# Order of the row maxima, and the place of two groups of transposes, in a causal attention kernel

### What is the reference?

```python
x = x + attention(layernorm(x) * gamma + beta)   # 4096 tokens, 256 wide, 16 heads of 16, causal
x = layernorm(x)
h = silu(x @ w1 * s1) * (x @ w2 * s2)            # 256 -> 1024
h = gelu(h @ h1 * s1h); h = gelu(h @ h2 * s2h)   # 1024 -> 1024, twice
out = layernorm(x + h @ w3 * s3)                 # 1024 -> 256
# attention: sim = q k^T / 4, masked above the diagonal, softmax(sim) @ v, all in fp32
```

### What does the change do?

Both orders hold the same units, and the same operations go into the list. From block 2 on, the units of a query tile are listed first for one pair of heads with all key chunks, then for the other. In each step the list had product, qk/v/maxT/acc work, second half of the step's units; now maxT and acc (but the very last acc ahead of the tail) stand behind the second half of the units. The lists of relays and of banks are worked out anew from the list.

```diff
 def maxima_of(B):
     if B < INTRO_QK:
         return [(i, c, p) for p in range(2) for i in range(TI) for c in range(B % NJ + 1)]
-    return [(i, c, p) for i in range(TI) for c in range(B % NJ + 1) for p in range(2)]
+    return [(i, c, p) for i in range(TI) for p in range(2) for c in range(B % NJ + 1)]
...
-        after, last = {}, {}
+        after, turns, last = {}, {}, {}
...
         for B in range(1, NB):
-            after.setdefault(START[B] - MAX_AHEAD + 1, []).append(("maxT", B))
+            turns.setdefault(START[B] - MAX_AHEAD + 1, []).append(("maxT", B))
...
             if B >= 2:
-                after.setdefault(START[B] - MAX_AHEAD + 1, []).append(("acc", B - 2))
+                turns.setdefault(START[B] - MAX_AHEAD + 1, []).append(("acc", B - 2))
                 last.setdefault(START[B] - MAX_AHEAD + 2, []).append(("out", B - 2))
...
-            self.ops += after.get(s, []) + units[half:] + last.get(s, [])
+            self.ops += after.get(s, []) + units[half:] + turns.get(s, []) + last.get(s, [])
```

### Where does the old version spend its time?

How to read it: one execution, slowest core, us unless ns; L and a number is a source line. 1 busy time by engine, 2 the same in 40 slices (tenths; PEclk the granted TensorE clock), 3 DMA queues, 4 the chain that set the end, 5 groups by cost and what they waited for, 6 DMA issues and landing times. The chain is left out here.

```text
span 2294.0 us, 40146 instructions
## 1 busy us (share of the span) xinstructions
PE 2268.6 (99%) x15394; PEld 1399.7 (61%) x15394; DVE 1738.2 (76%) x3768; ACT 1604.3 (70%) x3038; POOL 201.6 (9%) x237
## 2 busy tenths in 40 slices
PE   8999999999999999999999999999999999999998
PEld 4555555555555556555555555554588888888887
DVE  8999998988989897888879898996435544554543
ACT  4677887888999887888888899999723333332332
POOL 3211100011000102000010201001100000000000
PEclk9999999999999999999999999999999999999999
DMA  3110001100000200000020000205500000000000
GB/s 101 31 26 19 1 19 42 36 19 20 19 20 1 59 19 20 19 20 19 1 56 19 20 20 19 77 1 184 157 9 10 1 10 10 10 1 10 10 1 19
DMA packets 40035, 66.47 MB, mean 29 GB/s; under 512 B 9377, under 2 KB 19489, under 8 KB 38433
## 3 DMA queue, kind: packets, MB, share of 16 engines
q1 hardware_dynamic: 35136, 52.35, 8.2%
q0 software_dynamic: 4704, 11.53, 1.7%
HBM read 28.20 MB, written 4.19 MB: 14 GB/s over the span
## 5 line engine op out<-in xcount | busy, mean ns | idle before, releaser
L719 ACT ACTIVATE PR<-bank 128x512 f32<-128x512 f32 (+1 forms) x2176 | 1096.4, 591 | 74.6 <-PE bank L1066 68.3
L809 DVE TENSOR_REDUCE pm<-bank 128x1 f32<-128x512 f32 x1471 | 943.2, 682 | 145.9 <-PE bank L1040 124.8
L1083 PE MATMUL bank<-PR,V 128*17 128x512 f32 (+3 forms) x4608 | 553.2, 562 | 0.3 <-POOL PR L617 0.3
L1465 PE MATMUL bank<-e_hid,e_h_sb 128*128 128x512 f32 x2048 | 466.3, 389 | 0.0
L1061 PE MATMUL bank<-MR,ones 64*128 64x512 f32 (+3 forms) x2304 | 462.2, 383 | 1.4 <-DVE pm L809 0.2
L1465 PEld LDWEIGHTS bank<-e_hid,e_h_sb 128*128 128x128 f32 x2048 | 383.8, 188 | 81.2 <-DVE e_hid L1328 1.4
L1280 ACT ACTIVATE e_tmp<-bank,scales 128x512 f32<-128x512 f32 x128 | 88.3, 690 | 330.3 <-PE bank L1465 330.1
L1061 PEld LDWEIGHTS bank<-MR,ones 64*128 64x128 f32 x2304 | 236.5, 185 | 73.1 <-ACT PR L719 35.6
L812 DVE CUSTOM_DVE_ANT_0 bank<-bank,below 128x256 f32<-128x256 f32 (+3 forms) x512 | 237.0, 519 | 26.5 <-PE bank L1040 25.0
L1040 PE MATMUL bank<-KA,QX 64*128 64x512 f32 (+2 forms) x992 | 241.3, 441 | 3.1 <-ACT qk_sb L687 0.3
L1407 DVE CAST e_hid<-e_tmp 128x512 fp32r<-128x512 f32 x128 | 54.3, 424 | 245.8 <-ACT e_tmp L1280 245.8
(11 more groups left out here) (139 smaller groups left out, 1744.1 us busy)
## 6 DMA issues: line engine op xcount, KB each, us to landing
xnT<-in_h_dram SPq DMA_DIRECT2D x8, 1024.0 KB, 4.9
KA<-qk_hi SPq DMA_DIRECT2D x88, 64.0 KB, 2.2
KA<-qk_lo SPq DMA_DIRECT2D x88, 64.0 KB, 2.2
QX<-qk_hi SPq DMA_DIRECT2D x80, 64.0 KB, 2.2
QX<-qk_lo SPq DMA_DIRECT2D x80, 64.0 KB, 2.2
xres<-in_x_dram SPq DMA_DIRECT2D x8, 512.0 KB, 8.0
e_h_sb<-in_h_dram POOLq DMA_DIRECT2D x2, 2048.0 KB, 10.9
e_h_sb<-in_h_dram POOLq DMA_DIRECT2D x1, 4096.0 KB, 23.6
```

The costliest lines, as they stand in the source:

```text
L719: act.activation(PR[:, s % NPB, h, off:QB], ring_bank("score", s, h)[:, off:QB], ACT.Exp).then_inc(exp_done, 1)
L809: dve.reduce_max(pm[:, B % 2, i, a, p, 1 + c:2 + c], bank[:, :], AX.X).then_inc(mx_done, 1)
L1083: last = pe.matmul(ACC[32 * h:32 * h + VW, q:QB], V[:, v_tile(B, tile), GH * (B // NJ % 2) + h, :], PR[:, s % NPB, h, at:at + QB - q], sta ...
L1465: last = pe.matmul(RING[(4 + n) % NR][:, :], w[:, c, P * o:P * (o + 1)], hid[:, (T + layer) % 2, part, c, :], start=(c == 0 and part == 0) ...
```

### How fast was the old version?

| what | value |
|---|---|
| time, median of 3 runs | 2297.11 us (2296.6 to 2297.12) |
| profiled execution, its own time | 2295.67 us |
| span of its trace | 2294.0 us |
| TensorE busy (PE) | 2268.6 us, 99% |
| VectorE busy (DVE) | 1738.2 us, 76% |
| ScalarE busy (ACT) | 1604.3 us, 70% |
| granted TensorE clock | 0.998 |
| exponentials (L719) | 2176, mean 591 ns |
| copies: relay (L704), maxima (L710), sums (L735) | mean 599, 598 and 395 ns |
| maxima (L809), (L804), (L812) | 1471, 321 and 512; mean 682, 676 and 519 ns |

### Faster or slower?

Change in run time: -0.19%.

| | before | with the change |
|---|---|---|
| median | 2296.60 us (22 runs, 2295.24 to 2297.44) | 2292.38 us (22 runs, 2291.63 to 2293.30) |
| span of the trace | 2294.0 us | 2291.4 us |
| TensorE busy | 2268.6 us | 2268.1 us |
| DVE busy | 1738.2 us | 1741.4 us |
| ACT busy | 1604.3 us | 1611.6 us |

The ratio is 0.9981, 95% interval 0.9975 to 0.9988: 4.2 us less, a small but clear gain. TensorE's share is 99% in both.

What follows compares the result with a forecast made beforehand. The prediction took TensorE to bound the attention part, with ACT nearly as full. It summed 6 + 6 - 9, about +3 us, to 2300 us, range 2284 to 2314; chances: faster 0.32, same 0.28, slower 0.40.

Steps and rivals of the forecast that it cites:

- TensorE sets the time, a steady step takes 2.59 us: In attention, TensorE bounds a steady step: one product, two pairs of maxima and the scores, 2.59 us product to product.
- The added change between tile shapes costs 0.2 us in 31 steps, 6 us: Near block ends, transposes behind maxima add a TensorE trip each way: about 0.2 us a step, 6 us in 31 steps.
- Further relays cost ACT 0.2 us in each step, 6 us: Maxima right behind the product may be relayed, up to 0.6 us more ACT work; counted 0.2 us a step, 6 us.
- Maxima fed sooner and spread evenly on DVE bring 9 us: Gain of some 9 us, a twentieth of the DVE waits: narrow masked maxima two in a row, moved pairs feeding DVE.
- The strongest way to the other side: At blocks' ends DVE, not ACT, holds banks; a further twentieth of its 195 us goes and relays hide: about 2285 us.

### Why was the prediction wrong?

It forecast 2300 us and slower; measured were 2292.38 beside 2296.60 us, 4.2 us less. The time is inside its range of 2284 to 2314 us, the direction is wrong. The main cause of the gain is that TensorE waits less for PSUM banks that another engine still reads (350 matmuls start within 0.06 us of the end of the last read of their bank before, 310 after): 2.4 us from the new place of the transposes and 1.1 us from the new order of the maxima, each measured alone. The steps that failed are the two costs set against it, 6 us each, of which the kernel pays neither.

- **TensorE sets the time, a steady step takes 2.59 us.** Right for steady steps, which are unchanged. What failed was to carry this over to the blocks' ends, where TensorE's own work isn't all that counts. There the time from product to product stayed at 4.91 us whether the transposes stood ahead of the maxima or behind them, and in both cases TensorE waited on the way for a bank that ScalarE's exponentials held.
- **The added change between tile shapes costs 0.2 us in 31 steps, 6 us.** The size on TensorE was right (0.2 us from the product to the maxima behind the scores) and it was wrongly put into the sum. Over 15 ordinary block ends (all from block 7 to 29 but 8, 10, 14, 16, 18, 22, 24 and 26) the step with the transposes grew by 0.09 us (3.82 to 3.91), the next shrank by 0.22 (1.03 to 0.81), the one after grew by 0.13 (3.80 to 3.94): zero. The trip takes the place of a wait for a PSUM bank that stood there before. With the transposes moved in all steps but six, which changes 24 of them, the kernel took 2296.64 us (interval of the ratio 0.9989 to 1.0008) beside 2296.38: 5 us of trips aren't there. (At the end of block 30 no maxima are left to change places with, so the change alters 30 steps, not 31.) The Trainium skill, "TensorEngine Tiling (Array Packing)", section "Key Properties", states that changing the tiling mode drains TensorE. The trace agrees, with about 0.1 us for each change, but where a wait for a bank stood behind it the change cost nothing.
- **Further relays cost ACT 0.2 us in each step, 6 us.** This term was wrong. The relay came in where ACT waited for the transposed maxima: at the end of block 20 its wait there is 0.74 us without the relay and nothing with it. With the 23 relays held back the kernel took 2295.11 us beside 2294.36, which is inside the intervals but not the 4 to 5 us less that such a cost would give.
- **Maxima fed sooner and spread evenly on DVE bring 9 us.** There is a gain, about half of that, and a good part of it has another reason. Moving the transposes in only six of the 31 steps already brings 1.8 of the 2.4 us. At three of these six ends (blocks 6, 14 and 22, 1.39 us) the scores waited for banks that ScalarE was still copying, of a projection and of the transposed maxima, and with the transposes moved they take other banks. At the other three (blocks 10, 18 and 26, 0.87 us) VectorE was late behind the transposes, as the prediction has it. The new order of the maxima takes waits for VectorE away too: 109 matmuls in place of 128 start just as VectorE frees their bank, and 1 in place of 16 just as a relay does. It brings 1.1 us with this part alone; its largest items are a gain of 2.3 us in blocks 7, 15 and 23 and a loss of 1.5 us in blocks 5, 13 and 21. Restricted to short blocks it brings 2.2 us.
- **The strongest way to the other side**, that DVE holds the banks at the blocks' ends and ACT hides its relays, named 2285 us. ACT does hide its relays. DVE was what TensorE waited for at three block ends, not at all of them.

The two parts add up: 1.1 + 2.4 = 3.5 us, measured 4.2, within the intervals, and from block 2 on the traces give 1.45 + 2.56 us for the parts and 3.95 for both. They don't add up block by block: in blocks 11, 19 and 27 both together gain 2.1 us (125.45 to 123.35 us), where the order alone gives 0.6 and the place alone 0.9, and less elsewhere; why was not tried. Moving an operation in the list also changes which bank each later operation gets, and no run keeps the banks and changes the place or the order alone. How much of the gain comes from another choice of banks and how much from feeding VectorE sooner stays open.

The 1.3 us by which the profiled execution is behind at the start of block 2 is partly a later start of the first scores (39.94 beside 39.47 us). The first step of block 1 took 7.56 us with 24 steps moved, beside 6.45 before and 6.10 with all moved; what makes the first blocks uneven stays open.

The Trainium skill, "Perfetto Trace Analysis", section "Identifying the Most-Contended Engine", warns that the busy share of matmuls is no good measure of how near TensorE is to its limit. This case agrees: the share is 99% before and after, and 4.2 us went away all the same.

### What carries over to other kernels?

Where three engines are nearly even, cost a moved operation from one fixed point to the next (here from product to product), not by the engine that is busiest on average: here 0.2 us of added TensorE work was free where a wait for a bank stood behind it. Before naming the late engine, look up who read the bank last: a long idle time of VectorE (3.04 us) stood beside a wait that was ScalarE's. In this kernel it paid to put work that takes other banks between a projection and the transposes, so that the scores don't need the banks of both just as ScalarE copies them, and not to let four narrow maxima follow each other. An order that helps at one place can cost elsewhere; a table of durations by block shows this, and allows a change to be kept only where it pays.

### What did the runs show of the hardware?

- A change of tile shape on TensorE costs about 0.1 us each time: 0.34 us from a 64-row pair of maxima behind a product or transposes to the scores, and 0.43 us when it stands behind a product and 128-row transposes follow, beside 0.23 us between pairs of one kind; scores of 256 columns behind transposes take 0.22 us (1040.66 to 1040.88 us with the transposes alone moved), otherwise 0.12 us.
- A masked maximum of 128 columns takes DVE about 0.25 us from start to start (795.00 to 795.25 us in the kernel before), one of 512 columns 0.65 us: a quarter of the columns for four tenths of the time.
- A matmul that takes a bank starts at the earliest 0.05 us after the end of the last read of it: 0.052 us is the least of some 4400 such pairs in the kernel before (1042.08 us behind ScalarE's read that ended at 1042.03, 798.22 behind VectorE's at 798.16).
